# Sparse experts taken by pairs, with narrower rows, and six normalized tiles moved to GpSimd

**Trace summary.** One profiled execution on the slowest core, in us unless ns is written; L12 is line 12 of the kernel. 1 busy time (PEld: TensorE's weight loads), 2 busy tenths in 40 slices (PEclk: granted clock), 3 DMA queues, 4 the chain that ended last, 5 costly groups with the idle time before them and its releaser, 6 DMA issues.

```text
span 805.3 us, 14817 instructions
## 1 busy us (share of the span) xinstructions
PE 686.6 (85%) x5128; PEld 569.1 (71%) x5128; DVE 597.4 (74%) x1669; ACT 493.2 (61%) x1233; POOL 412.3 (51%) x521
## 2 busy tenths in 40 slices
PE   3998979967798789689998989988898888889795
PEld 2887867744488645567887878876677887878674
DVE  6566379797955579967788898875687777878558
ACT  3644568747644268637777666765444888888720
POOL 2444766953301223414554577767650776777730
PEclk9999977896999899979999999989997999999997
DMA  8999212200000060019100011135356999999248
GB/s 329 302 297 281 90 55 90 70 1 1 3 1 1 1 236 2 1 56 373 59 1 1 24 68 67 63 108 189 143 202 191 272 276 278 287 289 281 87 173 329
DMA packets 53409, 112.25 MB, mean 139 GB/s; under 512 B 8734, under 2 KB 30211, under 8 KB 51316
## 3 DMA queue, kind: packets, MB, share of 16 engines
q1 hardware_dynamic: 43668, 91.02, 35.9%
q0 software_dynamic: 9664, 20.25, 7.8%
HBM read 64.45 MB, written 50.54 MB: 143 GB/s over the span
## 4 chain that ended last, share of the span: by engine, by line
DVE 31%; PE 24%; ACT 13%; POOL 13%; issue 10%; DMA 8%; SPq 0%; POOLq 0%; DVEq 0%; ACTq 0%
POOL rows_out L2648 7%; DMA rows_out<-ye,di 5%; PE bank L306 4%; PE bank L307 3%; PE bank L308 3%; DVE sc L1972 3%; DVE qf L1986 3%; ACT p L1926 3%; DMA rw<-rows_out 2%; DVE qf L1981 2%; DVE HN L352 2%; DVE X L2318 1%; PE bank L1078 1%; DVE st L332 1%; ACT Qh L1933 1%
## 5 line engine op out<-in xcount | busy, mean ns | idle before, releaser
L2648 POOL DMA_INDIRECT rows_out<-ye,di x116 | 114.3, 985 | 61.9 <-issue 33.2
L2019 POOL TENSOR_SCALAR p<-p,ri 128x256 f32<-128x256 f32 x128 | 74.4, 591 | 74.7 <-DVE ri L1966 73.8
L1926 ACT ACTIVATE p<-sc,mn 128x256 f32<-128x256 f32 x128 | 64.1, 502 | 31.5 <-DVE mn L1972 31.5
L2222 POOL DMA_INDIRECT slots_in<-row,si x64 | 67.1, 1048 | 17.8 <-issue 14.6
L306 PE MATMUL bank<-x7h,w7h 128*96 128x192 f32 x232 | 62.5, 269 | 13.8 <-DVE h L2602 13.2
L2555 ACT ACTIVATE ye<-bank,wv 96x256 f32<-96x256 f32 x116 | 48.8, 474 | 24.3 <-DMA rows_out<-ye,di 21.1
L307 PE MATMUL bank<-x7l,w7h 128*96 128x192 f32 x232 | 59.6, 257 | 0.0
L308 PE MATMUL bank<-x7h,w7l 128*96 128x192 f32 x232 | 59.3, 256 | 0.0
L346 POOL TENSOR_TENSOR rs<-ve,neghalf 128x2 f32<-128x2 f32 x32 | 23.2, 729 | 68.1 <-DVE ve L340 67.7
L306 PE MATMUL bank<-w7h,h7h 96*96 96x256 f32 (+1 forms) x164 | 47.4, 289 | 10.2 <-ACT ye L2555 4.8
L2074 DVE TENSOR_TENSOR w7l<-w7f,w7h 128x640 fp32r<-128x640 f32 x60 | 49.5, 827 | 6.0 <-ACT w7h L2069 0.5
(11 more groups left out here) (423 smaller groups left out, 2579.4 us busy)
## 6 DMA issues: line engine op xcount, KB each, us to landing
w7f<-in_w SPq DMA_DIRECT2D x64, 320.0 KB, 8.8
xe<-slots_in SPq DMA_DIRECT2D x58, 288.0 KB, 10.3
slots_in<-zt SPq DMA_DIRECT2D x7, 2304.0 KB, 22.9
rows_out<-zt SPq DMA_DIRECT2D x8, 1024.0 KB, 10.3
rw<-rows_out SPq DMA_DIRECT2D x8, 1024.0 KB, 12.6
w0raw<-in_w SPq DMA_DIRECT2D x3, 768.0 KB, 11.0
wo<-in_w_o SPq DMA_DIRECT2D x1, 2048.0 KB, 13.6
rows_out<-ye,di POOLq DMA_INDIRECT x116
```

What stands on the lines that cost most here:

```text
L1926: a = A.activation(m.p6[k2 % 5][:, s, :], m.sc6[k2 % 3][:, s, :], ACT.Exp, bias=m.mn6[k2 % 5][:, s:s + 1], scale=-1.0, accum_out=m.su6[k2 ...
L2019: i = G.tensor_scalar(m.p6[j][:, s, :], m.p6[j][:, s, :], m.ri6[j][:, s:s + 1], 1.0, ALU.mult, ALU.mult)
L2222: G.indirect_dma_start(out=m.buf_in, out_offset=bass.IndirectOffsetOnAxis(ap=m.si7[:, t, j:j + 1], axis=0), in_=m.row7[:, t, :], in_offset ...
L2648: G.indirect_dma_start(out=m.buf_out, out_offset=bass.IndirectOffsetOnAxis(ap=m.di7[:, s, r:r + 1], axis=0), in_=m.ye7[s % NY][:, r, :], i ...
```

**Old kernel.**

| What | Value |
|---|---|
| runs | 801.7, 803.38 and 803.86 us |
| median | 803.38 us |
| profiled execution, own time | 807.09 us |
| its span | 805.3 us |
| mean granted clock of TensorE | 0.931 |

**Task.**

```python
def _layernorm(x, axis=-1, eps=1e-05):
    m = jnp.mean(x, axis=axis, keepdims=True)
    v = jnp.var(x, axis=axis, keepdims=True)
    return (x - m) / jnp.sqrt(v + eps)
...
    def _L3_ffn_ref(hidden_states, gate_w, gate_proj_w, up_proj_w, down_proj_w):
        x = hidden_states.reshape(-1, h)
        router_logits = x @ gate_w
        routing_weights, selected = jax.lax.top_k(router_logits, K)
        routing_weights = jax.nn.softmax(routing_weights, axis=-1)
        flat_sel = selected.reshape(-1)
        order = jnp.argsort(flat_sel)
        hidden_sorted = jnp.repeat(x, K, axis=0)[order]
        group_sizes = jnp.zeros((E,), jnp.int32).at[flat_sel].add(1)
        gate = jax.lax.ragged_dot(hidden_sorted, gate_proj_w, group_sizes)
        up = jax.lax.ragged_dot(hidden_sorted, up_proj_w, group_sizes)
        down = jax.lax.ragged_dot(jax.nn.silu(gate) * up, down_proj_w, group_sizes)
        unsort = jnp.argsort(order)
        out = down[unsort].reshape(-1, K, h)
        out = jnp.sum(out * routing_weights[..., None], axis=1)
...
    x = x + _L3_ffn_ref(_layernorm(x, axis=-1), L3_ffn_gate_w, ...)
```

**Change tried.**

**Narrower rows.** A row has 288 floats instead of 384: the token's 256, its eight slot numbers, its eight weights, and the base of its places. The scans are gone. `vector_lines` turns slots into lines of `buf_in` so that a load by pairs reads three rows per partition; `vector_own` compares the slots with the eight, multiplies by the exponentials, and `vector_row_weights` sums and scales. The full weights, which only the dense experts use, are made later. GpSimd makes tables once (`gpsimd_places`), and its scatters begin at `ago` 11 instead of 10.

**Pairs.** Experts of the sparse stage go by pairs: 384 rows, loaded in one transfer as 128 partitions of three rows (6 buffers), turned by three 128x128 transposes per half, scattered as three chunks of 128. The middle chunk holds 64 rows of each expert; both experts' down matmuls add into it, with 64 columns of zeros beside their own. Down matmuls, outputs and scatters have 128 rows. There are eight chunk buffers `ye`. VectorE finds weights and places of four experts at a time by five operations (`vector_meta`), from the slots in the loaded rows. The steps from turn to output are one iteration further apart.

**Normalization.** Six tiles in each ternary block are normalized on GpSimd (`gpsimd_apply`), right behind the reciprocal root.

```diff
-ROW = D + 2 * E7
+ROW = 288
+S8, W8, BASE = D, D + 8, D + 16
...
-NW, NX, NY = 12, 8, 4
+NW, NX, NY = 12, 6, 8
...
+    def gpsimd_apply(self, g):
+        G, m = self.nc.gpsimd, self.m
+        for t in (2 * g, 2 * g + 1):
+            G.wait_ge(*self.rstd.at(g + 1))
+            G.tensor_scalar(m.sh[:, t:t + 1], m.mv[:, t, 0:1], m.rs[:, t:t + 1], -1.0, ALU.mult,
+                            ALU.mult).then_inc(self.shift.sem, 1)
+        for t in (2 * g, 2 * g + 1):
+            G.wait_ge(*self.shift.at(t + 1))
+            G.tensor_scalar(self.rows[:, t, :], m.X[:, t, :], m.rs[:, t:t + 1], m.sh[:, t:t + 1], ALU.mult,
+                            ALU.add).then_inc(self.hn.sem, 1)
...
-            if k in (8, 10, 12):
-                nxt.vector_apply((k - 8) // 2)
...
                 nxt.gpsimd_rstd((k - 7) // 2)
+                nxt.gpsimd_apply((k - 7) // 2)
...
-                if ago == 8:
-                    r.vector_places(g)
-                if ago == 9:
+                if ago in (9, 11):
+                    r.vector_own(2 * g + (ago - 9) // 2)
+                if ago in (10, 12):
+                    r.vector_row_weights(2 * g + (ago - 10) // 2)
+                if ago == 14:
                     r.vector_weights(g)
...
+            if k == 24:
+                r.gpsimd_places()
...
+                if ago >= 11:
+                    r.gpsimd_scatter(g, ago - 11)
                 elif g:
-                    r.gpsimd_scatter(g - 1, ago + 6)
+                    r.gpsimd_scatter(g - 1, ago + 5)
...
+    def gpsimd_places(self):
+        G, m, c = self.nc.gpsimd, self.m, self.places
+        G.tensor_copy(m.row7[:, :, BASE:ROW], m.place[:].unsqueeze(2).to_broadcast([P, NT, ROW - BASE])).then_inc(
+            c.sem, 1)
+        G.iota(m.my7i[:], pattern=[[2 * CAP, (LAST - FIRST) // 2], [P, 3]], base=FIRST * CAP + 1,
+               channel_multiplier=1).then_inc(c.sem, 1)
+        G.iota(m.rank7i[:], pattern=[[1, 8]], base=1, channel_multiplier=0).then_inc(c.sem, 1)
+        G.wait_ge(*c.at(3))
+        G.tensor_copy(m.my7[:], m.my7i[:]).then_inc(c.sem, 1)
+        G.tensor_copy(m.rank7[:], m.rank7i[:]).then_inc(c.sem, 1)
...
-    def vector_places(self, g):
-        V, m = self.nc.vector, self.m
-        V.wait_ge(*self.mk.at(g + 1))
-        for t in (2 * g, 2 * g + 1):
-            V.tensor_tensor_scan(m.row7[:, t, D + E7:ROW], m.ones[:, 0:E7], m.mk7[:, t * 64:t * 64 + 64],
-                                 m.place[:, t:t + 1], ALU.mult, ALU.add).then_inc(self.places.sem, 1)
...
-        V.tensor_scalar(m.si7[:, p, :], m.s87[:, p, :], -1.0, None, ALU.add).then_inc(self.si.sem, 1)
+        self.vector_lines(g)
+    def vector_lines(self, g):
+        V, m, c = self.nc.vector, self.m, self.si
+        s = m.s87[:, 2 * g:2 * g + 2, :]
+        V.tensor_scalar(m.line7[:], s, 3.0, -3.0, ALU.mult, ALU.add).then_inc(c.sem, 1)
...
+        V.scalar_tensor_tensor(m.si7[:, 2 * g:2 * g + 2, :], m.pair7[:], 381.0, m.line7[:], ALU.mult,
+                               ALU.add).then_inc(c.sem, 1)
...
+    def vector_own(self, t):
+        V, m = self.nc.vector, self.m
+        eq = m.eq7[t % 2]
+        if t % 2 == 0:
+            V.wait_ge(*self.ex.at(t + 2))
+        V.wait_ge(*self.s8.at(t + 1))
+        V.tensor_tensor(eq[:], m.sl7[:, t, :].unsqueeze(1).to_broadcast([P, 8, E7]),
+                        m.s87[:, t, :].unsqueeze(2).to_broadcast([P, 8, E7]), ALU.is_equal).then_inc(self.rw.sem, 1)
+        V.wait_ge(*self.rw.at(6 * t + 1))
+        V.tensor_tensor(eq[:], eq[:], m.ex7[:, t % 4, :].unsqueeze(1).to_broadcast([P, 8, E7]),
+                        ALU.mult).then_inc(self.rw.sem, 1)
+    def vector_row_weights(self, t):
+        V, m = self.nc.vector, self.m
+        w = m.row7[:, t, W8:BASE]
+        V.wait_ge(*self.rw.at(6 * t + 2))
+        V.reduce_sum(w, m.eq7[t % 2][:], AX.X).then_inc(self.rw.sem, 1)
+        V.wait_ge(*self.rw.at(6 * t + 3))
+        V.reduce_sum(m.sm7[:, t:t + 1], w, AX.X).then_inc(self.rw.sem, 1)
+        V.wait_ge(*self.rw.at(6 * t + 4))
+        V.reciprocal(m.r7[:, t:t + 1], m.sm7[:, t:t + 1]).then_inc(self.rw.sem, 1)
+        V.wait_ge(*self.rw.at(6 * t + 5))
+        V.tensor_scalar(w, w, m.r7[:, t:t + 1], None, ALU.mult).then_inc(self.rw.sem, 1)
...
-            if i == 1:
-                r.vector_places(3)
+            if i in (1, 2):
+                r.vector_own(5 + i)
+                r.vector_row_weights(5 + i)
+            if i == 3:
                 r.vector_weights(3)
+            if i == FIRST + 1:
+                V.wait_ge(*r.wt.at(12))
...
+            if k < ns and k % 2 == 0:
+                j = k // 2
+                if j >= NX:
+                    S.wait_ge(*xt.at(2 * (j - NX) + 2))
+                    S.wait_ge(*meta.at(5 * ((j - NX) // 2) + 5))
+                S.dma_start(m.xe7[:, j % NX], rows(m.buf_in, FIRST + k)).then_inc(xld[j % NX].sem, 16)
...
-        for c in range(2):
-            for r in range(2):
-                i = T.transpose(B[s % 2][:, c * CAP + r * 96:c * CAP + r * 96 + 96],
-                                m.xe7[s % NX][:, r, c * 128:c * 128 + 128], m.ident[0:96, 0:96])
+        for r in range(3):
+            i = T.transpose(B[c][:, r * 128:r * 128 + 128], m.xe7[:, j % NX, r, c * 128:c * 128 + 128], m.ident[:])
...
-        for r in range(2):
-            c = slice(w.start + 96 * r, w.start + 96 * r + 96)
-            d = mm3(T, B[4 + s % 2][0:96, r * 256:r * 256 + 256], m.h7h[n][:, c], m.h7l[n][:, c],
-                    wh[0:96, 384:640], wl[0:96, 384:640], True, True)
+            T.wait_ge(*gap.at(6))
+        for i in range(2):
+            c = slice(s % 2 * 256 + i * 128, s % 2 * 256 + i * 128 + 128)
+            shared = s % 2 != i
+            d = mm3(T, out_bank(q + i), m.h7h[n][:, c], m.h7l[n][:, c], wh[0:96, 384:640], wl[0:96, 384:640],
+                    not shared or i == 1, not shared or i == 0, skip_group_check=True)
...
+        for k in range(ns + 11):
+            if 7 <= k < ns + 7:
+                tensor_up(k - 7)
+            if k >= 11:
+                tensor_down(k - 11)
...
+        if s % 2 == 0:
+            A.wait_ge(*meta.at(5 * (j // 2) + 4))
+        for q in (3 * j,) if s % 2 == 0 else (3 * j + 1, 3 * j + 2):
+            if q >= NY:
+                A.wait_ge(*ysc[q % NY].at(16 * (q // NY)))
+            A.activation(m.ye7[q % NY][:], out_bank(q), ACT.Copy, scale=m.wd7[:, 0, q:q + 1]).then_inc(ye.sem, 1)
...
-    def vector_meta(s):
-        e = FIRST + s
-        V.wait_ge(*xld[s % NX].at(16 * (s // NX + 1)))
-        V.tensor_copy(m.wv7[:, s, :], m.xe7[s % NX][:, :, D + e]).then_inc(meta.sem, 1)
-        V.tensor_copy(m.di7[:, s, :], m.xe7[s % NX][:, :, D + E7 + e]).then_inc(meta.sem, 1)
+    def vector_meta(n):
+        b, step = divmod(n, 4)
+        n = min(2, ns // 2 - 2 * b)
+        at = slice(2 * b % NX, 2 * b % NX + n)
+        q = slice(6 * b, 6 * b + 3 * n)
+        o = m.own7[b % 2][:, 0:3 * n, :]
+        v = m.pick7[b % 2][:, :, 0:3 * n, :]
+        if step == 0:
+            V.wait_ge(*xt.at(4 * b + 2 * n))
...
+        G.wait_ge(*prev.at(8 * FIRST))
+        for n in range(3):
+            for to in (m.h7h[n], m.h7l[n]):
+                G.memset(to[:, CAP:512 - CAP].bitcast(F32), 0.0).then_inc(gap.sem, 1)
         G.wait_ge(*m.cleared.at(16 * 8))
-        for s in range(ns):
-            G.wait_ge(*ye.at(s + 1))
-            for r in range(2):
-                G.indirect_dma_start(
-                    out=m.buf_out, out_offset=bass.IndirectOffsetOnAxis(ap=m.di7[:, s, r:r + 1], axis=0),
-                    in_=m.ye7[s % NY][:, r, :], in_offset=None, bounds_check=NONE - 1,
-                    oob_is_err=False).then_inc(ysc[s % NY].sem, 16)
+        for q in range(chunks):
+            if q % 6 == 0:
+                G.wait_ge(*meta.at(5 * (q // 6) + 5))
+            G.wait_ge(*ye.at(q + 1))
+            G.indirect_dma_start(
+                out=m.buf_out, out_offset=bass.IndirectOffsetOnAxis(ap=m.di7[:, q:q + 1], axis=0),
+                in_=m.ye7[q % NY][:], in_offset=None, bounds_check=NONE - 1,
+                oob_is_err=False).then_inc(ysc[q % NY].sem, 16)
```

188 lines of the change are left out of this document (103 added, 85 removed).

**Predicted.** The prediction took GpSimd's scatters to bound the sparse stage, with TensorE and DMA close behind. Its terms, -15.1 +0.8 -3.2 +5.4 +0.5 +5.4 -2.8, gave -9.0 us: 794.4 us, range 784 to 805.

**Outcome.** New time over old: 0.971, so faster.

The changed kernel takes 779.83 us (779.11 to 781.18), the kernel before 803.62 in the same rounds: a ratio of 0.971, with a 95% interval of 0.9665 to 0.9754.

The account below looks back on a forecast made before the run.

Parts of the forecast that it names:

- I take 2.28: Sparse stage: period per expert 2.28 us, between TensorE's 2.20 and DMA's 2.41 at 282 GB/s; with first intervals, -15.1 us.
- The ends: Behind the last expert: ScalarE's waits of 1.84 and 1.34 us for buffers held by scatters both go, -3.2 us.
- GpSimd leaves the bound: Sparse stage: three scatters of 128 rows per pair for four of 96, 2.02 us per expert instead of 2.64.
- Routing: VectorE's added routing work: +5.4 us in the last attention stage, +0.5 for GpSimd's tables and copy, +5.4 in the head.
- the turn in the head: Ahead of the sparse stage's first up: one more turn of three transposes, with cast and low half, +0.8 us.
- Normalization: Bit-linear stages: six tiles each move to GpSimd; -2.2 us for one pair and 0.6 of another, -2.8 in all.
- The rival of a VectorE held beside GpSimd: Ternary blocks: each of six moved pairs holds VectorE 1.47 us, making the normalization term +6.0, 803.2 us; chance 0.03.
- the second: Rival: TensorE full at period 2.20, covers hold, routing +0.8, half the normalization lost; sum -16.4, 787.0 us; chance 0.10.
- DMA at its bytes: Rival, sparse stage: DMA stays at 282 GB/s, period 2.41, 801.3 us; chance 0.12 together with the scatter costing by rows.
- late loads: Rival, sparse stage: row loads come late and slower, period 2.56, sum +5.8, 809.2 us; chance 0.11.
- a scatter that costs by its rows: Rival, sparse stage: scatter of 128 rows takes 1.59 us, 2.4 per expert, 801 us; chance 0.12 together with DMA's.
- routing without cover: Rival, last attention stage: no waits absorb VectorE's routing work, +10.2 us instead of +5.4, 799.2 us; chance 0.07.

Follow-up runs that it names:

- the run with more bytes: Kernel after with one more unused transfer of 131 KB per pair of experts, over 128 partitions, 0.747 MB per expert instead of 0.681: 780.55 us.
- one slot: Kernel after with the row weights' compare, multiply and first reduction done for one of eight slots, leaving the weights in the rows wrong: 773.79 us.
- weights in the row: Kernel after with the 64 weights left in each row (330 floats), without the routing's compare, multiply and reductions; VectorE copies weights out by stride: 774.67 us.

**Why the prediction was wrong.**

**The sparse stage's period.** The step that failed is "I take 2.28", between 2.20 and 2.41. It is 2.15, 52 x 0.13 = 6.8 us. The upper bound was wrong as a bound: the 282 GB/s of the earlier trace rows held for loads over 96 partitions, and the other rows, 368 GB/s over 128, came nearer; the run with more bytes still moved 349 GB/s. At that rate 0.681 MB take 1.95 us, an estimate, less than TensorE's 2.15. Two of the rows, at 282 (30 to 50 us) and 368, were also misread: they are stores of zeros and not row loads, and in the first DMA was not full, at a share of 0.91. The lower bound was 0.05 too high: three transposes for four save 0.11 us per expert, and the products cost 0.07 more. Of that, 0.03 are the down products with their wider stationary side (653.15 to 653.88 instead of 717.61 to 718.31), the three hundredths that the prediction took without a row; 0.04 come in the first product behind the transposes, whose shape is as before.

**A mean against a period.** 52 intervals of before, 133.65 us in all, hold the quick last ones, where turns and ups have run out; a steady 2.28 was set against their mean, 2.57. After, they take 109.45 us, 2.10 each, although the steady period is 2.15: another 2.3 us.

**The ends.** Of the stage's -31.4, 24.2 lie in those 52 intervals and 1.0 in the first five; 6.2 go behind the last expert, where 3.2 were expected. ScalarE's two waits for buffers there did not go but fell, from 1.84 and 1.34 us to 0.63 and 0.95. What the sum did not have is TensorE's clock. Before, it waited 2.00 and 1.49 us for ScalarE, and then ran the first products of the next dense expert at the lower level; after, it does not. Before first:

```profile
762.74:769.09 6.35, 6.35 (x19) 4.67 (x20) 0.00 (x0) 1.67 (x5) 4.68 (x6) 0.55 0.19 51
...
737.69:740.66 2.97, 2.97 (x15) 2.10 (x14) 0.00 (x0) 0.95 (x2) 2.36 (x3) 1.00 0.23 79
```

Twelve of these products take 2.78 us instead of 4.78.

**GpSimd leaves the bound**: hardly. A scatter of 128 rows takes 0.98 us with 0.30 of issue, less than the 1.35 taken, but one in six takes 0.55 longer (start, us):

```profile
667.20 1.53 POOL L2758 DMA_INDIRECT rows_out<-ye,di  x1 [0.30 <-DVE wd L2698]
669.03 0.98 POOL L2758 DMA_INDIRECT rows_out<-ye,di  x1 [0.30 <-issue]
...
675.78 1.53 POOL L2758 DMA_INDIRECT rows_out<-ye,di  x1 [0.30 <-DVE wd L2698]
```

The row names VectorE's places, but those that this scatter needs were written at 660.45, and it came no later than the others, 0.30 us behind the one ahead; what makes it longer stays open. With it GpSimd takes 8.58 us for six, 2.15 per expert: it goes with TensorE, and only 0.3 us per four experts are left over, in one longer wait for ScalarE (0.61). That is why the last scatter still ends long after the last gated product at 734.20, and the final row loads do gate the sums, against the prediction:

```profile
747.57 0.98 POOL L2758 DMA_INDIRECT rows_out<-ye,di  x1 [0.30 <-issue]
...
769.86 1.23 DVE L2714 TENSOR_TENSOR rw<-rw 128x1024 f32<-128x1024 f32 x1 [0.79 <-DMA rw<-rows_out]
...
773.25 1.22 DVE L2714 TENSOR_TENSOR rw<-rw 128x1024 f32<-128x1024 f32 x1 [0.53 <-DMA rw<-rows_out]
```

VectorE waits 0.79 and 0.53 us for them, most of the rest's +1.8 against the first trace of before, which has no such wait. The second has one of 1.48 us, and against it the rest is 0.4 longer: these loads could gate the sums in the kernel before too.

**Routing**: right in size, +8.4 and +10.9 by the two traces of before for +12.1 with the turn in the head, but in the attention stage by luck. The prediction counted two groups there at 2.7 us each. The trace has three, six tiles, with the last compare at 551.07 us; at 2.7 they would be 8.1 us, and the stage became 3.9 and 4.9 longer. VectorE's busy time in it rose by 13.8 us, and its wait for the heads' high half fell from 22.7 to 14.0 (in the first group from 4.7 to 2.1): the cover was larger than taken. That this wait is gone, as foretold, is not so. In the head the price was right in kind: 5.4 us more work on VectorE, without cover.

**Normalization**: the first pair's term, -2.2, is what the block shows at like clocks by the estimate above, -2.3. But the attention behind the block, set at 0, became about as much longer in most traces, and the second block loses 0.4 to 0.9 where 0.6 were to be won; of the -2.8 nothing is left that the traces show. The rival of a VectorE held beside GpSimd is not borne out: VectorE's busy time in the block falls from 33.75 to 30.58 us, more than the 2.20 of the pair.

**The rivals**: the second, 787, had the right engine, TensorE, but shared the sum's mistakes. DMA at its bytes is refuted by the run with more bytes, late loads by TensorE's 80 of 80 us, a scatter that costs by its rows by its 0.98 us, and routing without cover (+10.2 in the stage) by +3.9 and +4.9.

**What to carry to other kernels.**

Where two engines end at almost the same period, lifting one shows little: take each away alone before pricing both. A rate of transfers belongs to their shape; 282 GB/s over 96 partitions is no bound for loads over 128. Set period against period, and ends apart. A few microseconds between medians can be the clock's: compare stretches at like clocks, and take in what follows them.

**What the runs showed of the hardware.**

A row load in two transfers over 96 and 32 partitions raised DMA's share from 0.94 to 1.04 at the same bytes; in three transfers over 128 it rose to 0.98. By the Trainium skill, page "SBUF — State Buffer", section "Door 1: The DMA port swizzle", partitions 0 to 63 lie on eight of sixteen ports and 64 to 127 on the other eight.
Waits of TensorE in the head of 4.26 us (kernel after), 2.83 (one slot) and 2.73 (weights in the row) were followed by 5.1, 6.1 and 6.5 us at a granted clock of 0.50, a wait of 2.20 (kernel before) by one of 1.00. In the kernel after VectorE did not wait for these products, and the clock cost nothing that the trace shows. In the two other runs it waited for them, 1.25 and 2.72 us, which takes back part of what was saved.
